# The last two chunks of a feed-forward sum in banks of their own, their second block in halves of the tokens

## The chip, the cores and the metric

The kernel runs on all 8 cores of one Trainium2 chip. Each core computes 512 of the 4 x 1024 tokens; two cores share a sequence. The metric is the device time in microseconds of the slowest core. Three runs of the kernel before took 113.83, 114.91 and 114.74 us, a median of 114.74 us. A further execution was profiled; it took 114.92 us.

## The reference

One transformer layer in float32, on x of shape 4 x 1024 x 256:

```
x = x + attention(layernorm(x))          # linear attention: softmax of q over a head's 16 channels,
                                         # softmax of k over the tokens, state = k^T v, q @ state,
                                         # a second layernorm with gain and bias, @ Wo.T + bo
x = x + moe(layernorm(x))
moe(f): combine = weights of the best 4 of 16 experts (sigmoid router, 2 of 4 groups), times 2.5
        out = sum over experts e of combine[:, e] * (relu(f @ up_e.T) ** 2) @ down_e.T
            + (relu(f @ shared_up.T) ** 2) @ shared_down.T
```

Each expert has 128 hidden channels and the shared part has 512, so the feed-forward layer is a sum of 20 chunks of 128 hidden channels: chunks 0 to 3 are the shared part, chunks 4 to 19 the 16 experts. The output of a core is the residual `x1` plus that sum.

## The kernel before

The text writes the program of every engine by hand, with semaphores; nothing is planned or reordered by a compiler. Nearly every product is split into three: an operand is held as a rounded part (`hi`) and what is left of it (`lo`), and hi x hi, lo x hi and hi x lo are summed in PSUM.

The layer has an attention part, a router, and the feed-forward part over the 20 chunks. In the feed-forward part the moving operand always holds the core's 512 tokens, and a chunk j goes through these steps:

- `up(j)` on TensorE (L512, products at L496): six matmuls of 512 columns into one of the four banks `HID_BANKS` = 0, 3, 4, 7. For the first three chunks it is done in halves of 256 tokens (`up_by_half`, L501).
- `weigh(j)` on VectorE (L984, instructions at L997 and L1001): relu, the expert's weight and the square, into one of two `Y_BANKS`.
- `square(j)` on ScalarE (L674): the rounded part `y_hi`. Then `y_low(j)` on VectorE (L1008): the rest, `y_lo`. Both are held in four buffers that take turns.
- `down(j)` on TensorE (L523, matmul at L538): six matmuls of 512 columns, three for each of the two blocks of 128 output channels. Block 0 is summed over all 20 chunks in bank 5, block 1 in bank 6 (`DOWN_BANKS`). Its last matmul increments `y_used`, which frees the buffer for `y_hi` and `y_lo`.

The main loop (L597) issues `up(s)` and then `down(s - 4)`. `up` ends with chunk 19, so `down(16)` to `down(19)` follow each other with nothing between them. In `down(19)` the three matmuls of block 0 come first, then the three of block 1; the last of each block increments `down_full`.

The end of the kernel: VectorE does `y_low(19)`, waits for `down_full` and adds the residual `x1T` to each block (L1088, two instructions of 128x512 from a bank to `out_chan`). SyncE waits for each sum (`summed`) and starts its store (L280): 128 rows of 512 tokens, 256 KB. Two stores, one for each block, then a wait for both of them. SyncE, TensorE, VectorE, ScalarE and GpSimd work through their instructions in the order written. By then ScalarE and GpSimd have nothing left to do.

Of the kernel before, what the change touches and what calls it, by code (L numbers as in the profile page):

```python
# [16 lines left out]
ALU = mybir.AluOpType  # L17
# [4 lines left out]
P = 128  # L22
EPS = 1e-5
BANK = 512
PIECE = 512
# [8 lines left out]
LAG = 4  # L34
EARLY = 3
AHEAD = 6
HID_BANKS, Y_BANKS, DOWN_BANKS = (0, 3, 4, 7), (1, 2), (5, 6)
# [2 lines left out]
PE_SPREAD = 2  # L40
G_LOADS = ((PE_SPREAD, 4), (4, 8), (8, 12), (12, 16))
G_BANK, SPREAD_BANK = 5, (6, 5)


def layer_kernel(nc, x, weights, rows, columns, identity, masks, out):
    SEQ, C = x.shape
    TOK = out.shape[1]
    KC = C // P
    OWN, ALL = TOK // P, SEQ // P
    HALVES = SEQ // TOK  # L50
    CH = weights.shape[1] // PIECE - 4
# [4 lines left out]
    HB = 4  # L56
# [3 lines left out]
    K_W, Q_W, O_W, F_W = 0, PIECE, 2 * PIECE, 3 * PIECE  # L60

    with ExitStack() as ctx:
        def sb(name, shape, dt=F32):
            return ctx.enter_context(nc.sbuf_tensor(name, shape, dt))

        def sem(name):
            return ctx.enter_context(nc.semaphore(name))

        w_hi = sb("w_hi", [P, (3 + CH) * PIECE], F32R)
        w_lo = sb("w_lo", [P, (3 + CH) * PIECE], F32R)  # L70
# [52 lines left out]
        y_hi = xT_hi[:].rearrange("p k n -> p (k n)")[:, 0:HB * TOK].rearrange("p (b n) -> p b n", b=HB)  # L123
        y_lo = xT_lo[:].rearrange("p k n -> p (k n)")[:, 0:HB * TOK].rearrange("p (b n) -> p b n", b=HB)
# [3 lines left out]
        x1T = q_chan  # L128
# [3 lines left out]
        out_chan = x_const.rearrange("p t c -> p (t c)").rearrange("p (k n) -> p k n", n=TOK)  # L132
# [8 lines left out]
        bank = ctx.enter_context(nc.psum_tensor("bank", [P, 8, BANK], F32))  # L141
# [53 lines left out]
        hid_full, relu_done, rooted, squared, y_hi_done, y_lo_done, y_used = (  # L195
            sem("hid_full"), sem("relu_done"), sem("rooted"), sem("squared"), sem("y_hi_done"), sem("y_lo_done"), sem("y_used"))
        down_full, summed, stored = sem("down_full"), sem("summed"), sem("stored")
        dve_step = sem("dve_step")

        def f_columns(j):  # L200
# [10 lines left out]
        def f_lo_done(j):  # L211

            return f_w_lo, j + 1
# [18 lines left out]
        @block.sync  # L232
        def _(sp):
            own = x[0:TOK, :].rearrange("(p t) c -> p t c", t=OWN)
            other = x[TOK:SEQ, :].rearrange("(p t) c -> p t c", t=OWN)
            sp.dma_start(x_tok[:, 0:2, :], own[:, 0:2, :]).then_inc(x_in[0], 16)
            sp.dma_start(x_tok[:, 2:4, :], own[:, 2:4, :]).then_inc(x_in[1], 16)
            sp.dma_start(raw_k[:], weights[:, 0:PIECE]).then_inc(k_in, 16)
            sp.dma_start(x_tok[:, 4:6, :], other[:, 0:2, :]).then_inc(x_in[2], 16)
            sp.dma_start(x_tok[:, 6:8, :], other[:, 2:4, :]).then_inc(x_in[3], 16)  # L240
            sp.dma_start(raw_q[:], weights[:, PIECE:2 * PIECE]).then_inc(q_in, 16)
            sp.dma_start(col_c[:], columns).then_inc(columns_in, 16)
            sp.dma_start(row_c[:], rows.partition_broadcast(P)).then_inc(rows_in, 16)
            sp.dma_start(mask_c[:], masks).then_inc(mask_in, 16)
            sp.dma_start(raw_o[:].rearrange("p k c -> p (k c)"), weights[:, 3 * PIECE:4 * PIECE]).then_inc(o_in, 16)
            sp.dma_start(raw_v[:].rearrange("p k c -> p (k c)"), weights[:, 2 * PIECE:3 * PIECE]).then_inc(v_in, 16)

            def f_load(load):
                if load >= SLOTS:

                    for j in range((load - SLOTS) * PER_LOAD, (load - SLOTS + 1) * PER_LOAD):
                        sp.wait_ge(*f_lo_done(j))
                at = (4 + load * PER_LOAD) * PIECE
                sp.dma_start(raw_f[:, load % SLOTS, :], weights[:, at:at + PER_LOAD * PIECE]).then_inc(
                    f_in[load % SLOTS], 16)

            def g_load(n):

                lo, hi = G_LOADS[n]
                if n == 0:  # L260
                    sp.wait_ge(g_saved, 16)
                if lo >= 2 * GB:

                    sp.wait_ge(weighed, hi - 2 * GB)
                sp.dma_start(g_slots[(lo // GB) % 2][:, lo % GB:lo % GB + hi - lo, :],
                             g_dram[lo:hi, :].partition_broadcast(P)).then_inc(g_spread[n], 16)

            for load in range(8):
                f_load(load)
            sp.wait_ge(gT_out, 1)  # L270
            sp.dma_start(g_dram, g_chan).then_inc(g_saved, 16)
            for n in range(2):
                g_load(n)
            f_load(8)
            f_load(9)
            g_load(2)
            g_load(3)
            for c in range(KC):
                sp.wait_ge(summed, c + 1)
                sp.dma_start(out[c * P:(c + 1) * P, :], out_chan[:, c, :]).then_inc(stored, 16)  # L280
            sp.wait_ge(stored, 16 * KC)

        @block.tensor
        def _(pe):
# [227 lines left out]
            def up(j):  # L512
                pe.wait_ge(f_w_hi, j + 1)
                pe.wait_ge(*f_lo_done(j))
                if j >= len(HID_BANKS):

                    pe.wait_ge(*hid_read(j - len(HID_BANKS)))
                if HID_BANKS[j % len(HID_BANKS)] == GATE_BANK:

                    pe.wait_ge(gate_exp, 1)  # L520
                up_product(j, slice(0, TOK)).then_inc(hid_full, 1)

            def down(j):  # L523
                if j == 0:

                    pe.wait_ge(g_rows_out, PE_SPREAD)
                passes = [(w_hi, y_hi), (w_lo, y_hi), (w_hi, y_lo)]
                order = [(n, c) for n in range(3) for c in range(KC)]
                if j == CH - 1:

                    order = [(n, c) for c in range(KC) for n in range(3)]
                pe.wait_ge(y_hi_done, j + 1)
                for at, (n, c) in enumerate(order):
                    w, part = passes[n]
                    if order.index((2, 0)) == at:
                        pe.wait_ge(y_lo_done, j + 1)
                    col = F_W + j * PIECE + C + c * P
                    mm = pe.matmul(bank[:, DOWN_BANKS[c], :], w[:, col:col + P], part[:, j % HB, :],  # L538
                                   start=j == 0 and n == 0, stop=j == CH - 1 and n == 2)
                    if j == CH - 1 and n == 2:  # L540
                        mm.then_inc(down_full, 1)
                if j < CH - 1:
                    mm.then_inc(y_used, 1)

            pe.wait_ge(ones_set, 1)
            warm(18, 7)
# [43 lines left out]
            g_rows(1)  # L590
            up(EARLY + 3)
            down(0)
            down(1)
            up(2 * SHARED - 1)
            for j in range(2, SHARED):
                down(j)
            for s in range(2 * SHARED, CH + LAG):  # L597
                if s < CH:
                    up(s)
                down(s - LAG)  # L600

        @block.scalar
        def _(act):
# [170 lines left out]
        def _(dve):  # L774
            v = nc.vector
# [208 lines left out]
            def weigh(j):  # L984

                e = j - SHARED
                dve.wait_ge(hid_full, j + 1)

                if j - HB < SHARED:
                    dve.wait_ge(squared, j - HB + 1)  # L990
                if e < PE_SPREAD:
                    dve.wait_ge(g_rows_out, e + 1)
                for n, (lo, _) in enumerate(G_LOADS):
                    if e == lo:
                        dve.wait_ge(g_spread[n], 16)
                hid = bank[:, HID_BANKS[j % len(HID_BANKS)], :]
                v.scalar_tensor_tensor(out=u[:, j % HB, :], in0=hid, scalar=0.0, in1=g_of(e), op0=ALU.max,  # L997
                                       op1=ALU.mult).then_inc(weighed, 1)
                dve.wait_ge(weighed, e + 1)
                dve.wait_ge(y_lo_done, j - YR + 1)  # L1000
                v.scalar_tensor_tensor(out=bank[:, Y_BANKS[j % YR], :], in0=hid, scalar=0.0, in1=u[:, j % HB, :],  # L1001
                                       op0=ALU.max, op1=ALU.mult).then_inc(rooted, 1)
# [81 lines left out]
                    y_low(j - 1)  # L1084
            y_low(CH - 1)
            for c in range(KC):
                dve.wait_ge(down_full, c + 1)
                v.tensor_tensor(out_chan[:, c, :], bank[:, DOWN_BANKS[c], :], x1T[:, c, :], ALU.add).then_inc(summed, 1)  # L1088

        @block.gpsimd  # L1090
        def _(pool):
# [104 lines left out]
```

## Time and profile before

| what | value |
|---|---|
| median of three runs | 114.74 us (113.83 to 114.91) |
| the profiled execution, its own time | 114.92 us |
| its span on the page's core | 113.0 us |
| spans of the 8 cores in it | 111.5 to 113.1 us |
| TensorE matmul busy | 102.9 us, 91% |
| VectorE busy | 78.2 us, 69% |
| ScalarE busy | 50.9 us, 45% |
| GpSimd busy | 36.4 us, 32% |

A span reaches from a core's first to its last instruction; the 114.92 us of the execution also hold what lies around it. Busy time is the time in which an engine's compute instructions run, waits left out. The trace that is read below is that of core 2, with a span of 113.1 us. All times in it count from the start of its span.

### The profile page before, as it was taken

To read this page: it belongs to the slowest core of one execution; us is meant where nothing else is said; L and a number is where in the kernel's file an instruction comes from. 1 tells how busy PE (TensorE), PEld (TensorE's weight loads), DVE (VectorE), ACT (ScalarE), POOL (GpSimd) and SP (SyncE) were. 2 spreads that over 40 slices of the span, in tenths; PEclk is the share of its full clock that TensorE was granted. 3 is DMA by queue.
4 is the path that set the end of the run, shared out by engine and by line. 5 is a ranking of instruction groups with operands and counts; after the bars stand their busy time and mean duration, and the time that the engine had idled before them with its cause. 6 is when DMAs were issued, how large, how long until landed. Compare 5 with 4: busy or idle time off the path is not lost.

```text
span 113.0 us, 1714 instructions; the slowest of 8 cores (111.5 to 113.1 us)
## 1 busy us (share of the span) xinstructions
PE 102.9 (91%) x590; PEld 88.8 (79%) x590; DVE 78.2 (69%) x203; ACT 50.9 (45%) x107; POOL 36.4 (32%) x35
## 2 busy tenths in 40 slices
PE   6947999999998797999969999999999999999970
PEld 6944789879997796889948888888888888888850
DVE  0299997897945799742886390999777777777340
ACT  4046327679765231526787943347433322222100
POOL 0004540469799900000000467075754400000000
PEclk9999589999999999999999999999999999999999
DMA  2899997000602574000000089999346000000004
GB/s 76 178 254 289 324 293 265 13 0 6 183 0 29 174 210 145 4 0 0 6 0 0 12 129 170 275 238 345 151 128 244 0 0 0 0 6 0 0 0 186
DMA packets 4072, 12.24 MB, mean 108 GB/s; under 512 B 592, under 2 KB 848, under 8 KB 3680
## 3 DMA queue, kind: packets, MB, share of 16 engines
q1 hardware_dynamic: 3920, 12.06, 38.1%
q8 instruction: 5, 0.08, 0.3%
q10 hardware_dynamic: 144, 0.07, 0.2%
q14 instruction: 3, 0.02, 0.1%
HBM read 11.57 MB, written 0.56 MB: 107 GB/s over the span
## 4 chain that ended last, share of the span: by engine, by line
PE 73%; DVE 17%; DMA 4%; ACT 2%; issue 2%
PE bank L538 24%; PE bank L496 20%; PE bank L305 7%; PE bank L377 7%; DMA x_tok<-x 4%; PE bank L334 3%; PE bank L461 2%; PE bank L487 2%; DVE x_tok L907 2%; PE bank L295 1%; DVE stats L898 1%; DVE stats L820 1%; PE bank L424 1%; DVE x_tok L1088 1%; PE bank L369 1%
## 5 line engine op out<-in xcount | busy, mean ns | idle before, releaser
L1101 POOL TENSOR_TENSOR w_lo<-raw_f,w_hi 128x512 fp32r<-128x512 f32 x20 | 25.7, 1293 | 39.9 <-ACT w_hi L643 39.8
L674 ACT ACTIVATE xT_hi<-bank 128x512 fp32r<-128x512 f32 x20 | 12.0, 601 | 25.4 <-DVE bank L1001 23.7
L1008 DVE TENSOR_TENSOR xT_lo<-bank,xT_hi 128x512 fp32r<-128x512 f32 x20 | 13.6, 683 | 2.7 <-ACT xT_hi L674 2.6
L496 PE MATMUL bank<-f_hi,w_hi 128*128 128x512 f32 (+1 forms) x46 | 13.3, 370 | 0.0
L496 PE MATMUL bank<-f_hi,w_lo 128*128 128x512 f32 (+1 forms) x46 | 12.9, 362 | 0.0
L496 PE MATMUL bank<-f_lo,w_hi 128*128 128x512 f32 (+1 forms) x46 | 12.9, 362 | 0.0
L538 PE MATMUL bank<-xT_hi,w_hi 128*128 128x512 f32 x40 | 12.6, 392 | 0.0
L538 PE MATMUL bank<-xT_hi,w_lo 128*128 128x512 f32 x40 | 12.5, 390 | 0.0
L538 PE MATMUL bank<-xT_lo,w_hi 128*128 128x512 f32 x40 | 12.5, 389 | 0.0
L643 ACT ACTIVATE w_hi<-raw_f 128x512 fp32r<-128x512 f32 x20 | 12.2, 626 | 0.0
L1001 DVE SCALAR_TENSOR_TENSOR bank<-bank,e_chan 128x512 f32<-128x512 f32 x16 | 11.2, 699 | 0.5
L288 PE MATMUL bank<-ones_c 128*128 128x128 f32 x66 | 9.6, 312 | 1.1 <-DVE eps_c L1012 1.1
L288 PEld LDWEIGHTS bank<-ones_c 128*128 128x128 f32 x66 | 9.3, 227 | 1.1 <-DVE eps_c L1012 1.1
L997 DVE SCALAR_TENSOR_TENSOR e_chan<-bank,xn 128x512 f32<-128x512 f32 x8 | 5.5, 688 | 5.7 <-DMA xn<-g_dram 2.9
L496 PEld LDWEIGHTS bank<-f_lo,w_hi 128*128 128x128 f32 x46 | 8.2, 188 | 1.4
L496 PEld LDWEIGHTS bank<-f_hi,w_lo 128*128 128x128 f32 x46 | 8.2, 188 | 1.4
L496 PEld LDWEIGHTS bank<-f_hi,w_hi 128*128 128x128 f32 x46 | 8.0, 189 | 1.1
L538 PEld LDWEIGHTS bank<-xT_hi,w_hi 128*128 128x128 f32 x40 | 7.4, 188 | 1.7 <-ACT xn L700 0.3
L538 PEld LDWEIGHTS bank<-xT_hi,w_lo 128*128 128x128 f32 x40 | 7.5, 188 | 1.6
L538 PEld LDWEIGHTS bank<-xT_lo,w_hi 128*128 128x128 f32 x40 | 7.5, 188 | 1.6
L377 PE MATMUL bank<-e_tok,xn 128*128 128x128 f32 x64 | 7.7, 277 | 0.2 <-ACT e_tok L632 0.2
L997 DVE SCALAR_TENSOR_TENSOR e_chan<-bank,e_tok 128x512 f32<-128x512 f32 x8 | 5.5, 689 | 3.4 <-PE bank L496 3.4
(143 smaller groups left out, 169.4 us busy)
## 6 DMA issues: line engine op xcount, KB each, us to landing
raw_f<-weights SPq DMA_DIRECT2D x10, 512.0 KB, 9.7
e_tok<-g_dram SPq DMA_DIRECT2D x2, 1024.0 KB, 8.5
x_tok<-x SPq DMA_DIRECT2D x4, 256.0 KB, 5.3
xn<-g_dram SPq DMA_DIRECT2D x1, 1024.0 KB, 9.1
xn<-g_dram SPq DMA_DIRECT2D x1, 512.0 KB, 7.2
out<-x_tok SPq DMA_DIRECT2D x2, 256.0 KB, 2.3
row_c<-rows SPq DMA_DIRECT2D x1, 392.0 KB, 8.7
raw_k<-weights SPq DMA_DIRECT2D x1, 256.0 KB, 5.8
```

The lines of the kernel that those rows point to most:

```text
L288: pe.matmul(bank[:, at, 0:P], ones_c[:], ones_c[:], start=True, stop=True)
L305: mm = pe.matmul(bank[:, K_BANK[h][c], :], w[:, at:at + P], a[:, k, h * TOK:(h + 1) * TOK], start=first, stop=last)
L334: mm = pe.matmul(dst, a[:, k, t * P:(t + 1) * P], w[:, w_at + k * C:w_at + (k + 1) * C], start=first and n == 0, stop=n == 3 * KC - 1, ski ...
L377: mm = pe.matmul(bank[:, XE_BANK[c][k], c * P:(c + 1) * P], xn[:, t, k * P:(k + 1) * P], e_tok[:, t, c * P:(c + 1) * P], start=t == 0, sto ...
L496: mm = pe.matmul(bank[:, HID_BANKS[j % len(HID_BANKS)], tokens], w[:, at:at + P], a[:, k, tokens], start=n == 0, stop=n == 3 * KC - 1)
L538: mm = pe.matmul(bank[:, DOWN_BANKS[c], :], w[:, col:col + P], part[:, j % HB, :], start=j == 0 and n == 0, stop=j == CH - 1 and n == 2)
L643: a.activation(w_hi[:, f_columns(j)], f_raw(j), ACT.Copy).then_inc(f_w_hi, 1)
L674: a.activation(y_hi[:, j % HB, :], y, ACT.Copy).then_inc(y_hi_done, 1)
L997: v.scalar_tensor_tensor(out=u[:, j % HB, :], in0=hid, scalar=0.0, in1=g_of(e), op0=ALU.max, op1=ALU.mult).then_inc(weighed, 1)
L1001: v.scalar_tensor_tensor(out=bank[:, Y_BANKS[j % YR], :], in0=hid, scalar=0.0, in1=u[:, j % HB, :], op0=ALU.max, op1=ALU.mult).then_inc(ro ...
L1008: v.tensor_tensor(y_lo[:, j % HB, :], bank[:, Y_BANKS[j % YR], :], y_hi[:, j % HB, :].bitcast(F32), ALU.subtract).then_inc(y_lo_done, 1)
L1101: g.tensor_tensor(w_lo[:, f_columns(j)], f_raw(j), w_hi[:, f_columns(j)].bitcast(F32), ALU.subtract).then_inc(f_w_lo, 1)
```

## The change

The sum over chunks 0 to 17 stays in banks 5 and 6. Chunks 18 and 19 (`LATE` = 2) no longer go there. Their down products are issued after `down(17)` by a new function `down_late`, in three groups (`ENDS`): block 0 with all 512 tokens into bank 0, block 1 with tokens 0 to 255 into bank 3, block 1 with tokens 256 to 511 into bank 4. Each group has its six matmuls (two chunks by three products) and ends with an increment of `down_full`. On VectorE, `y_used` = 18 lets two new instructions add banks 5 and 6 to `x1T` in place; then three sums, one for each group, add the group's bank to `x1T` and write `out_chan`. SyncE makes three stores: 256 KB, 128 KB and 128 KB, the last two with rows of 256 tokens.

```
+ENDS = ((0, slice(0, 512)), (1, slice(0, 256)), (1, slice(256, 512)))
+END_BANK = (0, 3, 4)
+LATE = 2
...
+        half_sum = sem("half_sum")
...
-            for c in range(KC):
-                sp.wait_ge(summed, c + 1)
-                sp.dma_start(out[c * P:(c + 1) * P, :], out_chan[:, c, :]).then_inc(stored, 16)
-            sp.wait_ge(stored, 16 * KC)
+            for n, (c, tokens) in enumerate(ENDS):
+                sp.wait_ge(summed, n + 1)
+                sp.dma_start(out[c * P:(c + 1) * P, tokens], out_chan[:, c, tokens]).then_inc(stored, 16)
+            sp.wait_ge(stored, 16 * len(ENDS))
...
                 order = [(n, c) for n in range(3) for c in range(KC)]
-                if j == CH - 1:
-
-                    order = [(n, c) for c in range(KC) for n in range(3)]
...
                     mm = pe.matmul(bank[:, DOWN_BANKS[c], :], w[:, col:col + P], part[:, j % HB, :],
-                                   start=j == 0 and n == 0, stop=j == CH - 1 and n == 2)
-                    if j == CH - 1 and n == 2:
-                        mm.then_inc(down_full, 1)
-                if j < CH - 1:
-                    mm.then_inc(y_used, 1)
+                                   start=j == 0 and n == 0, stop=j == CH - LATE - 1 and n == 2)
+                mm.then_inc(y_used, 1)
+
+            def down_late():
+
+                for n, (c, tokens) in enumerate(ENDS):
+                    for j in range(CH - LATE, CH):
+                        pe.wait_ge(y_lo_done, j + 1)
+                        col = F_W + j * PIECE + C + c * P
+                        for w, part in ((w_hi, y_hi), (w_lo, y_hi), (w_hi, y_lo)):
+                            mm = pe.matmul(bank[:, END_BANK[n], tokens], w[:, col:col + P], part[:, j % HB, tokens],
+                                           start=j == CH - LATE and w is w_hi and part is y_hi,
+                                           stop=j == CH - 1 and part is y_lo)
+                    mm.then_inc(down_full, 1)
...
             for s in range(2 * SHARED, CH + LAG):
                 if s < CH:
                     up(s)
-                down(s - LAG)
+                if s < CH + LAG - LATE:
+                    down(s - LAG)
+            down_late()
...
             for c in range(KC):
-                dve.wait_ge(down_full, c + 1)
-                v.tensor_tensor(out_chan[:, c, :], bank[:, DOWN_BANKS[c], :], x1T[:, c, :], ALU.add).then_inc(summed, 1)
+                dve.wait_ge(y_used, CH - LATE)
+                v.tensor_tensor(x1T[:, c, :], bank[:, DOWN_BANKS[c], :], x1T[:, c, :], ALU.add).then_inc(half_sum, 1)
+            for n, (c, tokens) in enumerate(ENDS):
+                dve.wait_ge(half_sum, c + 1)
+                dve.wait_ge(down_full, n + 1)
+                v.tensor_tensor(out_chan[:, c, tokens], bank[:, END_BANK[n], tokens], x1T[:, c, tokens],
+                                ALU.add).then_inc(summed, 1)
```

## Rows read from the trace of the kernel before

**Rows 1.** All cores: span and mean granted TensorE clock.

```profile
core 2: 113.1 us, clock 0.985
core 6: 111.5 us, clock 1.000
```

**Rows 2.** Windows, core 2 then core 6: us, engines busy (instructions), clock, DMA share, GB/s.

```profile
8.50:11.30 2.80, 1.72 (x9) 1.06 (x9) 2.70 (x11) 1.90 (x4) 1.17 (x1) 0.96 0.99 286
11.30:14.10 2.80, 2.80 (x7) 2.18 (x8) 2.73 (x9) 1.29 (x4) 1.26 (x2) 0.50 0.98 295
8.50:11.30 2.80, 2.17 (x10) 1.46 (x11) 2.73 (x12) 1.53 (x5) 1.27 (x1) 1.00 1.04 285
11.30:14.10 2.80, 2.73 (x15) 2.04 (x14) 2.70 (x6) 0.67 (x2) 2.06 (x4) 1.00 1.01 350
```

**Rows 3.** Chain that ended last, from 100 us: start us, us, what.

```profile
102.87 6.13 PE bank L538 x27
109.03 1.37 DVE x_tok L1088 x2
```

**Rows 4.** SyncE's waits from 109 us: for whom, us in total, times, longest.

```profile
SPq L62 <- DMA out<-x_tok: 1.9, 1, 1.9
```

**Rows 5.** Timeline to the end: start us, us, engine line op operands count [idle before].

```profile
106.33 0.61 PE L538 MATMUL bank<-xT_lo,w_hi 128*128 128x512 f32 x2
...
106.78 0.62 PE L538 MATMUL bank<-xT_hi,w_hi 128*128 128x512 f32 x2
...
108.14 0.39 PE L538 MATMUL bank<-xT_hi,w_hi 128*128 128x512 f32 x1
...
108.60 0.39 PE L538 MATMUL bank<-xT_lo,w_hi 128*128 128x512 f32 x1
...
109.03 1.37 DVE L1088 TENSOR_TENSOR x_tok<-bank,q_chan 128x512 f32<-128x512 f32 x2 [3.34 <-PE bank L538]
...
109.28 0.39 PE L538 MATMUL bank<-xT_lo,w_hi 128*128 128x512 f32 x1
109.74 1.02 SPq L280 DMA_DIRECT2D out<-x_tok  x2
```

**Rows 6.** The output stores at L280: issue duration min/median/max, first and last start.

```profile
L280 SPq DMA_DIRECT2D out<-x_tok x2: 338/338/338, 109.7 to 110.4; - x2
...
DMA to landing us min/median/max: 2.2/2.2/2.3
```

**Rows 7.** Windows of 0.1 us at the stores, core 2, columns as in rows 2.

```profile
110.50:110.60 0.10, 0.00 (x0) 0.00 (x0) 0.00 (x0) 0.00 (x0) 0.00 (x0) 1.00 0.27 102
...
111.90:112.00 0.10, 0.00 (x0) 0.00 (x0) 0.00 (x0) 0.00 (x0) 0.00 (x0) 1.00 0.66 246
112.00:112.10 0.10, 0.00 (x0) 0.00 (x0) 0.00 (x0) 0.00 (x0) 0.00 (x0) 1.00 0.10 21
```

**Rows 8.** Timeline of TensorE at 51 us, `up_by_half`: matmuls of 256 columns.

```profile
51.32 0.40 PE L496 MATMUL bank<-f_lo,w_hi 128*128 128x256 f32 x2
...
52.04 0.40 PE L496 MATMUL bank<-f_lo,w_hi 128*128 128x256 f32 x2
```

**Rows 9.** Line L496: duration ns min/median/max, first and last start, forms.

```profile
L496 PE MATMUL bank<-f_hi,w_lo x46: 282/389/397, 49.9 to 102.0; 128*128 128x512 f32 x34, 128*128 128x256 f32 x12
```

**Rows 10.** VectorE by form: count | busy us, mean ns | idle before.

```profile
L1088 DVE TENSOR_TENSOR x_tok<-bank,q_chan 128x512 f32<-128x512 f32 x2 | 1.4, 692 | 3.3 <-PE bank L538 3.3
L891 DVE TENSOR_TENSOR w_lo<-bank,w_hi 128x256 fp32r<-128x256 f32 x2 | 0.8, 418 | 0.0
```

**Rows 11.** Timeline: VectorE's last work ahead of the end.

```profile
104.24 1.45 DVE L1008 TENSOR_TENSOR xT_lo<-bank,xT_hi 128x512 fp32r<-128x512 f32 x2
```

**Rows 12.** Transfers by line: count, KB each, median us from issue to landing.

```profile
g_dram<-raw_k SPq DMA_DIRECT2D x1, 32.0 KB, 1.6
mask_c<-masks SPq DMA_DIRECT2D x1, 72.0 KB, 8.7
```

## The prediction

> **What bounds the kernel now.** I read the cores first: 111.5 us at a full clock, 113.1 us at a mean granted clock of 0.985 [rows 1]. That difference arises far from the change: from 11.3 to 14.1 us core 2's TensorE had the lower of its two levels, 1.2 GHz, and core 6's the full 2.4; in the 2.8 us before, it had been busy for 1.72 us on core 2 and for 2.17 on core 6 [rows 2]. Then the chain of waits. From 102.87 us on it is TensorE alone at the down line, then 1.37 us of two VectorE sums [rows 3], then SyncE waiting 1.9 us for the output stores [rows 4]. So the end has three links: the products, the sums, the stores. The timeline gives their joints [rows 5]. A matmul of 512 columns follows the one before it by 0.2275 us (six from 106.78 to 108.14). Block 0's last matmul starts at 108.60 and its sum at 109.03: 0.43 us from the start of a last matmul to its reader. Block 1's last matmul starts at 109.28, so its bank is full at 109.71; the first sum ends at 109.72 (0.692 each [rows 10]), and the second runs until 110.41. The stores are issued at 109.74 and, as the 1.02 us hold two issues of 0.338 us [rows 6], at 110.42: each about 0.02 us behind its sum.
>
> The stores themselves I read in windows [rows 7]. Data starts to move at about 110.57, 0.83 us behind the first issue, and from there the DMA engines stay full until about 112.02: 512 KB in 1.45 us, 0.72 us for a store. The second store could have moved at 110.42 + 0.83 = 111.25 but follows the first, 111.29 to 112.02. It lands 2.25 us behind its issue [rows 6], at 112.67, which is 0.65 us after its last data; SyncE's wait of 1.9 us from 110.76 ends there too [rows 4]. The change touches nothing after that.
>
> **TensorE, part by part.** Down products of chunks 0 to 17 keep their number, order and pitch. Their last matmul is the second of the pair at 106.33 [rows 5], so it starts at 106.555. The late products begin in the slot at 106.78. Block 0: six matmuls of 512 columns, last start 106.78 + 5 x 0.2275 = 107.92, bank full at 107.92 + 0.43 = 108.35. Block 1 in halves: twelve matmuls of 256 columns instead of six of 512. Such a matmul is in the trace, each with its own weight load: six steps from 51.32 to 52.04, 0.12 us each [rows 8], and 0.282 us long against 0.389 [rows 9], so its reader can start 0.43 - 0.107 = 0.32 us after its start. The first half begins at 108.14, its last matmul at 108.74, full at 109.06; the second ends with a start at 109.46, full at 109.78. Against 109.71 that is 0.07 us later: 12 x 0.12 - 6 x 0.2275. The waits for `y_lo_done` that stand between the groups cost nothing: the last `y_low` ends at 105.69 [rows 11], a microsecond before the first is reached. Without that cover TensorE would stand there, with all three groups queued behind it.
>
> **VectorE.** It sat idle for 3.34 us before its first sum [rows 5]. The two new instructions go there. The nearest row is the sum it replaces, same shape and same kind of source, 0.692 us. They wait for the last matmul of `down(17)`: 106.555 + 0.43 = 106.98, and run to 107.68 and 108.37. Behind them in VectorE's queue stand the three sums, and behind those SyncE's stores. Sum 1 has its bank at 108.35 and VectorE at 108.37: until 109.06. Sum 2, of 128x256, is priced by the other sum of a bank and an SBUF operand in that shape, 0.418 us [rows 10]; its bank is full at 109.06, so it runs to 109.48. Sum 3 waits for TensorE until 109.78 and ends at 110.20. So VectorE pays five instructions and 2.9 us for two and 1.4 us, nearly all of it under TensorE, and the last sum ends 0.21 us earlier than now: the shorter last sum gives 0.27, the slower products take 0.07. The semaphore `half_sum` hides in the same way: it is set by 107.68 for sum 1 and by 108.37 for the others.
>
> **SyncE and the stores.** Issues at 109.08, 109.50 and 110.22, 0.338 us each, so none stands in the way of the next. Data of the first: 109.91 to 110.63. The second, 128 KB, could start at 110.33, follows the first, and at the measured rate needs 0.36 us: to 110.99. The third could start at 110.22 + 0.83 = 111.05, finds the engines free, and moves until 111.41; plus 0.65 it lands at 112.06. Now it is 112.67. The gain is 0.6 us: 0.2 from the earlier issue, 0.36 from half the bytes, 0.04 from no longer queuing. What the trace does not show is a store with rows of 1 KB. Bounds for its time from issue to landing: a store of 32 KB takes 1.6 us [rows 12], the store of 256 KB 2.25. My 1.84 lies between and is built from the same pieces. At the lower end the gain is 0.85 us, at the upper one 0.2; a price above the whole store's is the first rival below.
>
> The Trainium skill's page "DMA: Bandwidth & Descriptors", section "Rules for kernel authors", speaks against this part: it says to coalesce many small transfers into one large one. By that rule the split would give nothing, or a loss. The trace agrees in kind, as a store of 256 KB takes only 0.65 us more than one of 32 KB [rows 12]. The same page (section "Anatomy of one DMA") fits a transfer of the gpsimd path as 2.0 us and the bytes over 436 GB/s; by that fit, here only an estimate, half the bytes would save 0.30 us and the sum would be 0.54. The rows show another price for a store from SyncE, 1.6 to 2.25 us in all, and I go by them.
>
> **The sum.** 112.67 - 112.06 = 0.6 us off the profiled execution: 114.92 becomes 114.3. That execution lies 0.18 us above the median of the three runs, 114.74, so against the median I expect 114.1 us, 0.5% less. A measurement of this kernel tells no change from about 1%, so this is inside it.
>
> **Rival 1: packets of 1 KB cost as much as packets of 2 KB (slower).** Place: the DMA engines after the first store. Now 256 rows of 2 KB over 16 engines take 1.45 us, 0.09 us for each [rows 7]. If a row costs that whatever its length, the half stores take 0.72 us each: 110.63 to 111.35 and on to 112.07, landing at 112.72, 0.05 us later than now: 114.8 us. It decides from 0.09 us per row; at 0.045 my forecast holds. With a fixed cost on top for a third store, it could be 115.0. For it: no row here shows a store of short rows, and the mask's rows of 576 bytes took 8.7 us to land [rows 12]. Against it: those stood in a queue behind megabytes of loads, and the 32 KB store landed in 1.6 us. The rule of the Trainium skill's page "DMA: Bandwidth & Descriptors" on small transfers would come out this way. Chance 0.13.
>
> **Rival 2: VectorE becomes the bound.** Sum 1 has only 0.02 us between its two conditions. If the two added sums start late or each instruction costs more than the row, sums 1 and 2 shift with them. Up to 0.30 us (109.48 against 109.78) sum 3 does not notice; beyond that each delay moves the end one for one. If the two half sums ran as late as the first late group, after 108.35, the chain would be 108.35 + 1.38 + 0.69 + 0.42 + 0.42 = 111.26 in place of 110.20; the last store's data would start at 112.11 and land at 113.12, and the time is 115.2 us. The Trainium skill ("VectorE: DVE Perf Modes", section "Rules for kernel authors") asks for few instructions on VectorE rather than few semaphores, and five for two goes the other way. Against it: 3.34 us of idle time in the trace, in which 1.38 us are to fit, released by a semaphore that TensorE sets in the same way now after every chunk. Chance 0.05.
>
> **Rival 3: the granted clock early on decides.** A core with the stretch at 1.2 GHz ends up to 1.6 us after one without it [rows 1, 2], and the three runs spread over 1.1 us. If more or fewer cores have that stretch in the runs after, the median with 0.6 us gained could be 113.3 or 115.0. For it: the spread of the runs. Against a shift that lasts: all instructions before 106.78 stay as they are. Chance 0.17, most of it downward, because the gain comes first.
>
> **How the numbers follow.** The forecast, 0.65: 114.1, with 113.9 to 114.5 from the bounds of the store. Within 1% means 113.6 to 115.9. The forecast, rival 1 and rival 2 lie in it, but for the ends of rivals 1 and 2, where a cost per store or per sum is larger than priced: 0.03 each above 115.9. Rival 3 puts 0.12 below. Faster 0.12, same 0.82, slower 0.06. The range goes from 113.4, the forecast's lower bound with part of rival 3, to 114.9, with rival 1.
>
> **What would show it.** Right: in the trace after, the last two sums end about 0.2 us sooner after the down products of chunk 17 than now (3.85 us from 106.555 to 110.41; 3.65 expected); VectorE waits again, about 0.3 us, before sum 3; six starts of 256 columns 0.12 us apart; the third store lands 1.84 us behind its issue. Wrong: a landing of 2.2 us or more for a half store (rival 1); no VectorE wait before the last sum (rival 2); a gap on TensorE at the new function, which would mean that a wait or the weight loads for short matmuls show; or a time that differs by over 1% with the same tail, which is the clock.

## The result and the profile after

The changed kernel takes 113.68 us (median of 22 runs, 112.49 to 115.03), the kernel before in the same comparison 114.42 us (22 runs). The ratio is 0.9934 with a 95% interval of 0.9911 to 0.9958: 0.75 us less, with 0.48 to 1.02 us inside the interval. The forecast was 114.1 us and 0.6 us less, and a time within 1%. Of the 0.4 us between 114.1 and 113.68, 0.3 us is the kernel before itself: 114.42 us here, 114.74 in the three runs that the forecast started from. The profiled execution of the changed kernel took 113.44 us, its slowest core (core 5) has a span of 111.6 us, and all cores have a mean granted clock of at least 0.998, where four of the eight had 0.985 in the profile of before, as core 2 did [rows 1]. So the two spans can't be subtracted: part of their 1.5 us is the stretch at 1.2 GHz [rows 2], which core 5 does not have.

What can be compared is the tail. First the timeline of core 5 from VectorE's last `y_low` on (start us, us, engine, line, operands, count, idle time before; L539 is the down line, L550 the late one, L1020 `y_low`, L1100 the early sums, L1104 the three sums, L284 the stores; the rows name the memory, so x_tok is `out_chan`, q_chan is `x1T`, xT_hi and xT_lo are `y_hi` and `y_lo`):

```profile
103.37 1.45 DVE L1020 TENSOR_TENSOR xT_lo<-bank,xT_hi 128x512 fp32r<-128x512 f32 x2
...
105.46 0.62 PE L539 MATMUL bank<-xT_lo,w_hi 128*128 128x512 f32 x2
...
105.91 0.39 PE L550 MATMUL bank<-xT_hi,w_hi 128*128 128x512 f32 x1
...
106.11 1.29 DVE L1100 TENSOR_TENSOR q_chan<-bank,q_chan 128x512 f32<-128x512 f32 x2 [1.30 <-PE bank L539]
...
107.27 0.28 PE L550 MATMUL bank<-xT_hi,w_hi 128*128 128x256 f32 x1
...
107.54 1.14 DVE L1104 TENSOR_TENSOR x_tok<-bank,q_chan 128x512 f32<-128x512 f32 x2
...
108.26 1.50 SPq L284 DMA_DIRECT2D out<-x_tok  x3
...
108.58 0.28 PE L550 MATMUL bank<-xT_lo,w_hi 128*128 128x256 f32 x1
108.97 0.42 DVE L1104 TENSOR_TENSOR x_tok<-bank,q_chan 128x256 f32<-128x256 f32 x1 [0.29 <-PE bank L550]
```

The last matmul of `down(17)` starts at 105.69 (the second of the pair at 105.46), the early sums at 106.11, 0.42 us later, and they run under the late products. The twelve short matmuls start 0.12 us apart (107.27 to 108.58 in eleven steps). VectorE waits 0.29 us for the last of them, and the last sum ends at 109.39: 3.70 us after the start of the last `down(17)` matmul, against 3.85 in the kernel before [rows 5].

Then the stores of core 5 (transfer times, SyncE's wait, and DMA windows of 0.1 us with columns as in rows 2):

```profile
L284 SPq DMA_DIRECT2D out<-x_tok x3: 332/337/363, 108.3 to 109.4; - x3
...
DMA to landing us min/median/max: 1.8/2.2/2.4
...
SPq L65 <- DMA out<-x_tok: 1.5, 1, 1.5
...
110.10:110.20 0.10, 0.00 (x0) 0.00 (x0) 0.00 (x0) 0.00 (x0) 0.00 (x0) 1.00 0.65 205
110.20:110.30 0.10, 0.00 (x0) 0.00 (x0) 0.00 (x0) 0.00 (x0) 0.00 (x0) 1.00 0.54 184
110.30:110.40 0.10, 0.00 (x0) 0.00 (x0) 0.00 (x0) 0.00 (x0) 0.00 (x0) 1.00 0.85 297
...
110.60:110.70 0.10, 0.00 (x0) 0.00 (x0) 0.00 (x0) 0.00 (x0) 0.00 (x0) 1.00 0.48 154
110.70:110.80 0.10, 0.00 (x0) 0.00 (x0) 0.00 (x0) 0.00 (x0) 0.00 (x0) 1.00 0.19 62
```

The issues take from 108.26 to 109.76, so the third one starts at about 109.42. SyncE's wait ends 1.5 us behind 109.76, at 111.26: the third store lands about 1.8 us behind its issue. The dip at 110.2 is the seam between the second store's data and the third's, which starts 0.8 us after its issue and moves for about 0.43 us.

For a figure that does not hang on one core I take the same three marks from each of the 8 cores: the end of the last `y_low` (both kernels have it, and nothing before it is changed), the end of the last sum, and the end of SyncE's wait for the stores. On core 5 above these are 104.82, 109.39 and 111.26. Means of 8 cores, lowest and highest in brackets:

| us after the last `y_low` | last sum ends | stores landed (the tail) | stores, from the last sum |
|---|---|---|---|
| kernel before | 4.71 (4.70 to 4.71) | 6.84 (6.76 to 6.98) | 2.14 |
| changed kernel | 4.58 (4.57 to 4.58) | 6.42 (6.33 to 6.54) | 1.85 |

The tail is 0.42 us shorter: 0.13 from the sums, 0.29 from the stores. From core to core the mark of the sums repeats to 0.01 us, that of the stores to 0.2. SyncE's wait is printed to 0.1 us, so these means of landings are good to about 0.02 us. Runs that were clearly longer, mostly with a lower clock on the cores of one die, are left out of the ratios, and in a profile of such a run only the other die is read, with its cores named.

### The profile page after: what moved, and what is told of

It reads as the page before. It is cut to its first block, busy times and chain, and to the rows that moved or that the text cites. A ratio compares the mean times of both kernels' runs of the same rounds, so it can differ in the third digit from the quotient of the medians.

```text
span 111.6 us, 1733 instructions; the slowest of 8 cores (111.1 to 111.6 us)
## 1 busy us (share of the span) xinstructions
PE 103.2 (92%) x596; PEld 89.1 (80%) x596; DVE 79.7 (71%) x206; ACT 50.8 (45%) x107; POOL 36.3 (33%) x35
## 4 chain that ended last, share of the span: by engine, by line
PE 74%; DVE 15%; DMA 4%; ACT 2%; issue 2%; SPq 0%; DVEq 0%
PE bank L539 22%; PE bank L500 20%; PE bank L381 7%; PE bank L309 5%; DMA x_tok<-x 4%; PE bank L338 3%; PE bank L550 3%; PE bank L299 2%; PE bank L465 2%; PE bank L491 2%; DVE x_tok L919 2%; DVE stats L910 1%; PE bank L428 1%; PE bank L373 1%; PE bank L452 1%
## 5 line engine op out<-in xcount | busy, mean ns | idle before, releaser
L1020 DVE TENSOR_TENSOR xT_lo<-bank,xT_hi 128x512 fp32r<-128x512 f32 x20 | 13.6, 682 | 2.7 <-ACT xT_hi L686 2.6
L292 PE MATMUL bank<-ones_c 128*128 128x128 f32 x66 | 10.7, 336 | 1.1 <-DVE eps_c L1024 1.1
L292 PEld LDWEIGHTS bank<-ones_c 128*128 128x128 f32 x66 | 10.4, 250 | 1.1 <-DVE eps_c L1024 1.1
L539 PE MATMUL bank<-xT_hi,w_hi 128*128 128x512 f32 x36 | 11.2, 392 | 0.0
L539 PE MATMUL bank<-xT_hi,w_lo 128*128 128x512 f32 x36 | 11.1, 389 | 0.0
L539 PE MATMUL bank<-xT_lo,w_hi 128*128 128x512 f32 x36 | 11.1, 389 | 0.0
L539 PEld LDWEIGHTS bank<-xT_hi,w_hi 128*128 128x128 f32 x36 | 6.7, 188 | 1.6 <-ACT xn L712 0.2
L539 PEld LDWEIGHTS bank<-xT_hi,w_lo 128*128 128x128 f32 x36 | 6.8, 188 | 1.4
L539 PEld LDWEIGHTS bank<-xT_lo,w_hi 128*128 128x128 f32 x36 | 6.8, 188 | 1.4
```

What stands on the lines that cost most here:

```text
L292: pe.matmul(bank[:, at, 0:P], ones_c[:], ones_c[:], start=True, stop=True)
L1020: v.tensor_tensor(y_lo[:, j % HB, :], bank[:, Y_BANKS[j % YR], :], y_hi[:, j % HB, :].bitcast(F32), ALU.subtract).then_inc(y_lo_done, 1)
```

## The experiments

Three questions: which part of the change carries the gain; why the sums gave 0.13 and not 0.21; and why the comparison of times shows more than the tail does. Tails are measured as above; the text on record rounds that of the kernel before to 6.85.

**Block 1 kept whole.** The early residual and the banks of their own stay, the halves go:

```
-ENDS = ((0, slice(0, 512)), (1, slice(0, 256)), (1, slice(256, 512)))
-END_BANK = (0, 3, 4)
+ENDS = ((0, slice(0, 512)), (1, slice(0, 512)))
+END_BANK = (0, 3)
```

> Block 1 of the last two chunks is kept whole: two late groups of 512 columns, two sums of 128x512, two stores of 256 KB. Own banks and the early residual stay. The tail is counted from the end of VectorE's last y_low to the end of SyncE's wait for the stores; the mean of 8 cores is 6.85 us in the kernel before, 6.42 in the changed one. Theory A (the gain comes from the halves: a shorter last sum and half the bytes in the last store): the last sum ends where it did in the kernel before or 0.06 us later, tail 6.8 to 6.9, time within 0.2% of the kernel before. Theory B (the gain comes from the residual that is added early and the banks of their own): tail 6.4 to 6.5, ratio 0.993 to 0.996.

Measured: last sum ends at 4.78, tail 6.87 (6.84 to 6.95), ratio 0.9988 (0.9938 to 1.0038). That is theory A. VectorE on core 5:

```profile
105.39 1.29 DVE L1100 TENSOR_TENSOR q_chan<-bank,q_chan 128x512 f32<-128x512 f32 x2 [1.30 <-PE bank L539]
106.82 0.69 DVE L1104 TENSOR_TENSOR x_tok<-bank,q_chan 128x512 f32<-128x512 f32 x1
108.18 0.69 DVE L1104 TENSOR_TENSOR x_tok<-bank,q_chan 128x512 f32<-128x512 f32 x1 [0.67 <-PE bank L550]
```

The last sum waits 0.67 us for TensorE and is as long as ever. Banks of their own and the residual added early buy nothing by themselves. Whether the halves need them is not shown: no run cuts block 1 into halves and leaves all chunks in banks 5 and 6, where three sums would do in place of five.

**One store for block 1.** Products and sums in halves, one store of 256 KB after the last sum:

```
-            for n, (c, tokens) in enumerate(ENDS):
-                sp.wait_ge(summed, n + 1)
-                sp.dma_start(out[c * P:(c + 1) * P, tokens], out_chan[:, c, tokens]).then_inc(stored, 16)
+            for c in range(KC):
+                sp.wait_ge(summed, (1, 3)[c])
+                sp.dma_start(out[c * P:(c + 1) * P, :], out_chan[:, c, :]).then_inc(stored, 16)
```

> Products and sums in halves as changed, but block 1 is stored once, 256 KB, after the last sum. Theory A (0.36 us of the gain is half the bytes of the last store): tail 6.75 to 6.85 us, that is 0.3 to 0.4 over the changed kernel's 6.42; the last sum stays where it was. Theory C (a store costs mainly by the piece, rows of 1 KB gain nothing): tail no longer than 6.45.

Read on cores 0 to 3: last sum at 4.58 as in the changed kernel, tail 6.67 us, 2.10 from the last sum on. Theory C falls, as halving the store is worth 0.25 us (2.10 against 1.85). Theory A has the sign; its size, 0.3 to 0.4, was too large. The ratio, 0.9998 (0.9939 to 1.0056), cannot tell the two apart. The two stores of core 0 are issued over a microsecond apart, so neither queues behind the other:

```profile
L284 SPq DMA_DIRECT2D out<-x_tok x2: 337/338/338, 107.8 to 108.9; - x2
...
DMA to landing us min/median/max: 2.0/2.0/2.0
```

**Only one chunk late.** `LATE = 2` becomes `LATE = 1`; the early sums must wait for `down(18)`.

> Only chunk 19 is kept apart, so that VectorE's two early sums can start 1.36 us later, at chunk 18's last matmul. Theory A (VectorE's five sums must fit under TensorE): sums 1 to 3 follow each other with no wait between them, the last one ends about 1.0 us later than in the changed kernel, tail about 7.4 us, 0.4 to 0.5% slower than the kernel before. Rival (only the halves matter, the added sums are free wherever they stand): tail 6.4 to 6.5.

Measured: tail 7.52 us (7.37 to 7.68), ratio 1.006 (1.0008 to 1.0112), so it is 0.69 us slower than the kernel before, by the tail 0.68. VectorE of core 0:

```profile
106.47 1.29 DVE L1100 TENSOR_TENSOR q_chan<-bank,q_chan 128x512 f32<-128x512 f32 x2 [2.66 <-PE bank L539]
107.68 1.34 DVE L1104 TENSOR_TENSOR x_tok<-bank,q_chan 128x512 f32<-128x512 f32 x3
```

No wait is left between the five sums: this is the prediction's second rival made real, with VectorE as the bound. The last sum ends at 5.20, though, 0.62 us after that of the changed kernel and not 1.0. Three sums of 0.69, 0.42 and 0.42 us fit in 1.34, and two of 0.69 in 1.29: the rows of sums that wait for nothing overlap by about 0.1 us. The tail is long all the same: 2.32 us from the last sum on. The three stores now follow each other closely; on core 0 the third is issued 0.23 us behind its sum, as the issue before it lasts until then.

**One wait for `half_sum`.**

```
+            dve.wait_ge(half_sum, KC)
             for n, (c, tokens) in enumerate(ENDS):
-                dve.wait_ge(half_sum, c + 1)
                 dve.wait_ge(down_full, n + 1)
```

> The wait for half_sum stands once ahead of the three sums (for both halves of the residual) and not ahead of each. Theory A (each sum pays 0.06 us for a second wait between its bank being full and its start): the last sum starts 0.32 us after the start of the last matmul in place of 0.39, tail 6.36. Rival (the 0.39 us is the latency of a 256-column matmul and has nothing to do with the wait): 0.39 us as now, tail 6.42.

Measured: last sum at 4.51 (4.50 to 4.51), tail 6.32 us (6.26 to 6.48), ratio 0.9934 (0.9881 to 0.9987). Theory A. The chain of waits shows the place; first the changed kernel on core 5, where `DVEq` is VectorE's sequencer:

```profile
106.08 2.80 PE bank L550 x18
108.88 0.03 issue
108.91 0.02 DVEq L1103
108.93 0.04 issue
108.97 0.42 DVE x_tok L1104
```

Then the kernel with one wait, on core 6:

```profile
105.03 2.80 PE bank L550 x18
107.83 0.02 issue
107.85 0.42 DVE x_tok L1104
```

Two waits ahead of a sum put 0.09 us between the last matmul's end and the sum, one puts 0.02, though the semaphore in the first wait, `half_sum`, had been set 1.5 us before. The row in the chain is not that wait, though: L1103 is the line that waits for `down_full`, the bank. It has an instruction of its own in front of each of the three sums (changed kernel, core 5), and with one wait in front of the first sum only (core 6):

```profile
L1103 DVEq EVENT_SEMAPHORE  x3: 21/21/21, 107.5 to 108.9; - x3
...
L1103 DVEq EVENT_SEMAPHORE  x1: 21/21/21, 106.4 to 106.4; - x1
```

So a second wait moves the late one, for the bank, out of the sum and in front of it. The kernel with block 1 whole agrees: it has both waits too, and its last sum starts 0.50 us after the start of its last matmul, against 0.43 in the kernel before with one. Whether the two waits in the other order would hide the cost was not tried. A repetition of this kernel was timed as well:

> The kernel with a single half_sum wait once more, as the candidate that is faster than both. Tail 6.3 us, last sum's end 4.51 us after the last y_low; ratio to the kernel before 0.993 to 0.996. If the second wait cost nothing, it would be that of the changed kernel: 6.42 and 4.57.

The tail is 6.32 us again (6.26 to 6.46) and the last sum ends at 4.51. But the ratio is 1.0008 (0.9974 to 1.0041), where the same text gave 0.9934. The two intervals overlap, but the tail's 0.52 us, a ratio of 0.9955, lies in the first and not in the second. So the ratio of one comparison can lie as far off as its interval is wide or a little more, and an effect of this size is read from the tail.

**The changed kernel again.**

> The changed kernel once more, unedited, since the ratio of its time (0.9934, 0.75 us) and its shorter tail (0.42 us, 0.37%) are not the same size. Theory A (the tail is all the gain, the rest is the spread of the runs): ratio near 0.996, tail 6.4 us. Rival (something ahead of the tail also became shorter): ratio near 0.993 again with a tail of 6.4.

Ratio 0.9952 (0.9919 to 0.9986); tail 6.42 us (6.34 to 6.64), last sum at 4.58. The tail repeats as well as it can be read. Its 0.42 us, a ratio of 0.9963, lies inside this interval and just outside the first one. What made the first gain larger stays open. That something ahead of the tail became shorter is not excluded: on the cores with a full clock the last `y_low` ends between 104.30 and 104.71 us in the profile of before (cores 0, 5 and 6) and between 104.29 and 104.82 in that of the changed kernel. These show no such gain, but they spread wider than the 0.33 us in question.

The clock explains a part of the spread, as every run lists the mean granted clock of its cores. Here the runs that the ratios use are sorted by whether some core was below 0.99 (medians in us, number of runs in brackets):

| kernel compared | kernel before, no core below | kernel before, some core below | kernel compared, no core below | kernel compared, some core below |
|---|---|---|---|---|
| changed kernel again | 113.83 (11) | 114.49 (15) | 113.34 (4) | 114.13 (8) |
| one wait | 113.94 (9) | 114.53 (10) | 113.07 (3) | 113.69 (5) |
| one wait again | 113.80 (11) | 114.22 (8) | 113.51 (3) | 114.00 (9) |

In the kernel before, a run with such a core is 0.4 to 0.7 us longer. Compared like with like, the repeated changed kernel is 0.49 and 0.36 us faster, and the tail's 0.42 lies between. In the first comparison only 5 of 17 runs of the changed kernel had such a core, 8 of 12 here, so a part of its 0.75 us may be the clock; how large a part stays open, as the clocks of the kernel before are not on record there. Nor is the clock all of the spread: sorted so, the kernel with one wait is still 0.84 to 0.87 us faster in one comparison and 0.22 to 0.29 in the other.

**A last piece of 128 tokens, and two of them.** Both with one wait for `half_sum`:

```
+ENDS = ((0, slice(0, 512)), (1, slice(0, 384)), (1, slice(384, 512)))                              # first
+ENDS = ((0, slice(0, 512)), (1, slice(0, 256)), (1, slice(256, 384)), (1, slice(384, 512)))        # second
+END_BANK = (0, 3, 4, 7)                                                                            # second
```

> One half_sum wait as in the kernel with a single wait (tail 6.32), and block 1 split at 384 tokens, so the last sum, store and six matmuls hold 128 tokens. Theory D (a short matmul costs at least its weight load, about 0.11 us as in the router's matmuls of 32 columns): TensorE 0.27 us later, last sum 0.13 shorter, last store 64 KB and 0.2 us shorter: last sum ends 4.65 us after the last y_low, tail 6.25 to 6.3, nothing gained or lost. Theory E (below 256 columns each column costs more, so 128 columns take as long as 512): TensorE 0.97 us later, tail 7.0. Theory F (a matmul costs its columns alone, 0.06 us): tail 5.95 to 6.0.

> One half_sum wait, and block 1 in 256, 128 and 128 tokens with four stores: the cost of short matmuls doubled. Theory D: TensorE 0.6 us later than with two halves, last sum ends at about 4.98, tail 6.6. Theory E: TensorE 2.0 us later, tail 8.0. Theory F: tail 5.95 to 6.1, unless the fourth store queues behind the third.

Measured: the last sum ends at 4.63 in the first and 4.95 in the second, tails 6.60 (6.45 to 6.74) and 6.64 us (6.61 to 6.72), ratios 0.9939 (0.9907 to 0.9971) and 0.995 (0.9906 to 0.9994). For TensorE theory D holds in both (4.65 and 4.98 were expected). The first kernel's core 5:

```profile
107.72 0.34 PE L550 MATMUL bank<-xT_lo,w_hi 128*128 128x384 f32 x1
107.91 0.22 PE L550 MATMUL bank<-xT_hi,w_hi 128*128 128x128 f32 x1
107.97 0.27 PE L550 MATMUL bank<-xT_hi,w_lo 128*128 128x128 f32 x1
...
108.30 0.28 PE L550 MATMUL bank<-xT_hi,w_lo 128*128 128x128 f32 x1
108.41 0.27 PE L550 MATMUL bank<-xT_lo,w_hi 128*128 128x128 f32 x1
...
107.83 1.69 SPq L284 DMA_DIRECT2D out<-x_tok  x3
```

A matmul of 128 columns starts 0.11 us after the one before (only the second of the six comes after 0.06), one of 256 columns 0.12, one of 384 columns 0.175: half the columns of 256 save next to nothing. The tail of the first missed theory D (6.25 to 6.3) by 0.3 us, and that is a step of mine: sums 2 and 3 now follow each other at once, so on core 5 the second store, 192 KB, is issued at 108.69 and the last at 109.07, and the last one's data queues behind it. From the last sum to the landing it takes 1.97 us and not the 1.62 that I expected. The second kernel bears this out: its last store has the same 64 KB but is issued 0.68 us behind the one before it and not 0.38, and lands 1.69 us after the last sum. The split at 256 tokens is the better one.

**Three chunks late.** `LATE = 3`, with one wait for `half_sum`.

> Chunks 17 to 19 kept apart, with the single wait. VectorE's early sums then start about 1.36 us sooner. Theory A (with two chunks VectorE is already out of the way of the last sum, which TensorE releases): TensorE has six matmuls of 256 columns more in place of three of 512, 0.04 us, so the last sum ends at 4.5 to 4.56 and the tail is 6.3 to 6.4. Rival (VectorE's early sums still hold up the sums with two chunks late): tail below 6.2.

Measured: last sum at 4.54 (4.54 to 4.55), tail 6.31 us (6.30 to 6.32), ratio 0.9957 (0.9923 to 0.9992). Theory A: VectorE has room enough with two chunks. Between one chunk and two lies the point from which the second rival decides.

By the tail the version with two chunks and one wait beats both kernels: 6.32 us in each of two profiles, against 6.42 and 6.84. In times it cannot be told from the changed kernel.

## Why the prediction was right, and where it was not

- **What bounds the end** held: products, sums, stores, and only the last of each counts. The time fell in the class, the range and the direction that were forecast.
- **TensorE** held to 0.01 us: slots kept by the other products, 0.12 us for a matmul of 256 columns, no stop at the new function.
- **VectorE** held in its order: early sums under the products, 0.29 us of waiting before sum 3 (0.30 forecast). The step that failed is "The semaphore `half_sum` hides in the same way". Its value hides; the second wait in front of each sum does not, as it moves the wait for the bank into an instruction of its own. The last sum starts 0.39 us after the start of its last matmul, not 0.32, and the sums gave 0.13 us, not 0.21. The kernel with one wait gives 4.71 - 4.51 = 0.20 us, nearly the whole of the difference.
- **The new store** was sized right: 1.86 us from the last sum to its landing was forecast (110.20 to 112.06), 1.85 is the mean of 8 cores. That it fits so closely is partly luck: on core 5 the data moved for 0.43 us and not 0.36, and landed about 0.6 us after its last data and not 0.65. The term that was mis-sized is the old one. I measured it on core 2, 112.67 - 110.41 = 2.26 us; the mean of the 8 cores is 2.14, and the kernel with one store for block 1 has 2.10. So the stores gave 0.29 us and not 0.40. The tail's 0.42 us against the 0.6 forecast is these two terms, 0.07 and 0.11.
- **Rival 1** (a row of 1 KB costs as much as one of 2 KB) fell: the third store's 128 rows moved in about 0.43 us, 0.054 us for a row on one of 16 engines, where 0.09 was the point from which it decides and 0.045 my value. Nor did the stores of the changed kernel bear out, at this size, the rule of the Trainium skill on coalescing ("DMA: Bandwidth & Descriptors", section "Rules for kernel authors"): one store in place of two halves is 0.25 us slower. Where stores come close together a smaller last one did gain nothing, as the 384 and 128 split shows.
- **Rival 2** (VectorE as the bound) is real but does not begin here: it takes one chunk late instead of two, and then costs 0.69 us. My 115.2 us for it was 0.45 us slower than before; its three sums took 1.34 us and not the 1.53 that I added up, and its stores queued, which I had left out.
- **Rival 3** (the spread of the runs) is as large as I put it: two comparisons of one and the same kernel differed by 0.74%. That the measured 0.75 us lies nearer to the forecast of 0.6 than the tail's 0.42 does is no merit of the sum. That the clock makes this spread holds in part: runs with a core below 0.99 are 0.4 to 0.7 us longer in the kernel before, but like against like the two comparisons still differ by about 0.6 us, and what makes that is open.

## What to carry to other kernels

At the end of a kernel only the last product, the last reader and the last store count, so cut the last piece until the next link stops getting shorter: here 256 tokens, since matmuls of 128 columns take nearly as long and two stores close together queue. Work that is not the last piece, the early sums here, must be out of the reader's queue before the last piece arrives, and an old semaphore is best waited for once, ahead of the loop, so that the late wait stands alone in front of the step. For an effect of half a percent measure the stretch that the edit touches, on all cores, from a mark that both kernels share, and size a term on more than the slowest core.

## What I had not expected of the hardware

- A second wait in front of a VectorE instruction costs 0.07 us between the last matmul and the instruction, even when its semaphore was set 1.5 us earlier (0.39 against 0.32 us after the start of the matmul). In the rows it is then the late wait that has an instruction of its own.
- VectorE sums that wait for nothing overlap: two rows of 0.69 us in 1.29, and 0.69, 0.42 and 0.42 in 1.34.
- Matmuls of 128 columns with their own weights started 0.11 us apart, those of 256 columns 0.12.
